# Adding the probabilities of two key tiles on VectorE ahead of the product with ones, in two of four attention layers

### Which function is being tuned?

```python
scores = einsum('bhqd,bhkd->bhqk', q, k) * scale
attn = softmax(scores, axis=-1)            # exp(s - max) / sum over keys of exp(s - max)
out = einsum('bhqk,bhkd->bhqd', attn, v)
out = out.transpose(0, 2, 1, 3).reshape(B, LQ, D) @ W_o   # then bias and residual
```

### What was edited?

In layers 0 and 2, `pv` stands only at every second key tile. Ahead of it a new step `sum` has VectorE add the two probability buffers of the later key tile onto those of the earlier one (two additions of 128x1024), and TensorE multiplies the result by ones. `pv_half` stays at each key tile. The product with ones of a pair is put after the next group's `pv_half` in layer 0, and before it in layer 2; at the last group it follows at once. Layer 0 has eight probability buffers and layer 2 six, in place of four; the others lie in `wide` and `v`. ScalarE's copy of `num` waits for the last `pv_half` (step `values`) in place of the last `pv`. Layers 1 and 3 keep their order.

```diff
+PAIRED = (0, 2)
...
@@ layer_steps
+    waiting = []
...
-        steps += ([("pv_half", n, u, kt)] if n != 1 else []) + [("pv", n, u, kt)]
-        if kt == L.kt - 1:
-            steps.append(("heads", n, u))
-        if kt == 1 and u and n != 1:
+        if n in PAIRED:
+            steps += waiting if n == 2 else []
+            steps += [("pv_half", n, u, kt)] + ([("values", n, u)] if kt == L.kt - 1 else [])
+            steps += waiting if n == 0 else []
+            waiting = [("pv", n, u, kt)] + ([("heads", n, u)] if kt == L.kt - 1 else []) if kt % 2 else []
+            steps += [("sum", n, u, kt)] if kt % 2 else []
+            steps += waiting if g + 1 == len(groups) else []
+        else:
+            steps += ([("pv_half", n, u, kt)] if n != 1 else []) + [("pv", n, u, kt)]
+            if kt == L.kt - 1:
+                steps.append(("heads", n, u))
+        if kt == (2 if n in PAIRED else 1) and u and n != 1:
             steps.append(("at", n, u - 1))
...
@@ build
+        pt_slots = [pt[:, i] for i in range(PTB)]
+        pt_slots += [wide[:, 0, 2 * i:2 * i + 2, :] for i in range(2)]
+        pt_slots += [v[:, NT + 2 * i:NT + 2 * i + 2, :] for i in range(2)]
...
+        def slots_of(n):
+            return {0: 8, 2: 6}.get(n, PTB)
+
+        def probs(i):
+            n = SCORE_STEPS[i][1]
+            return pt_slots[(i - SINDEX[("score", n, 0, 0)]) % slots_of(n)]
+
+
+        def wait_slot(eng, i):
+            n = SCORE_STEPS[i][1]
+            if i - SINDEX[("score", n, 0, 0)] >= slots_of(n):
+                eng.wait_ge(pv_done, PV_OF[i - slots_of(n)])
+            elif n:
+                eng.wait_ge(pv_done, last_pv(unit_at(n - 1, LAYERS[n - 1].units - 1)))
...
@@ TensorE, pv_half and pv
                         wait_probs(pe, i + 4 // L.heads - 1)
+                        first = kt == 0
+                        if kind == "pv" and n in PAIRED:
+                            i, first = first_score(n, u, kt - 1), kt == 1
+                            if first and u:
+
+                                pe.wait_ge(sums_out, g)
+                            pe.wait_ge(sum_done, N_SUM[("sum", n, u, kt)])
...
-                                last = nc.tensor.matmul(den[rows, 0:L.queries], ones[:, :], p_, start=kt == 0, stop=kt == L.kt - 1)
-                        if kind == "pv":
-                            last.then_inc(pv_done, 1)
+                                last = nc.tensor.matmul(den[rows, 0:L.queries], ones[:, :], p_, start=first, stop=kt == L.kt - 1)
+                        last.then_inc(pv_done if kind == "pv" else half_done, 1)
...
@@ ScalarE
-                        if i >= PTB:
-                            act.wait_ge(pv_done, PV_OF[i - PTB])
-                        nc.scalar.activation(pt[:, i % PTB], score_banks[:, 2 * (i % 2):2 * (i % 2) + 2, :],
+                        wait_slot(act, i)
+                        nc.scalar.activation(probs(i), score_banks[:, 2 * (i % 2):2 * (i % 2) + 2, :],
...
-                    elif kind == "heads":
-                        g = unit_at(n, step[2])
-                        act.wait_ge(pv_done, last_pv(g))
+                    elif kind == "values" or (kind == "heads" and n not in PAIRED):
+                        act.wait_ge(half_done, N_HALF[("pv_half", n, step[2], L.kt - 1)])
...
@@ VectorE
+                    elif kind == "sum":
+                        i = first_score(n, step[2], step[3])
+
+                        dve.wait_ge(half_done, N_HALF[("pv_half", n, step[2], step[3] - 1)])
+                        wait_probs(dve, i + 1)
+                        nc.vector.tensor_tensor(probs(i - 2), probs(i - 2), probs(i), ALU.add)
+                        nc.vector.tensor_tensor(probs(i - 1), probs(i - 1), probs(i + 1), ALU.add).then_inc(sum_done, 1)
```

More of the change, by code:

```diff
@@ L491, in build @@
         exp_done, pv_done = sem("exp_done"), sem("pv_done")
+        half_done, sum_done = sem("half_done"), sem("sum_done")
         down_done = sem("down_done")
@@ L506, in build @@
         N_PV = order(("pv",))
+        N_HALF = order(("pv_half",))
+        N_SUM = order(("sum",))
         N_MLP = {("mlp_out", 0): NT, ("mlp_out", 3): NT + SHARE // P}
@@ L519, in build @@
         for _, n, u, s in SCORE_STEPS:
-            PV_OF.append(N_PV[("pv", n, u, s * LAYERS[n].heads // 4)])
+            kt = s * LAYERS[n].heads // 4
+            PV_OF.append(N_PV[("pv", n, u, kt | 1 if n in PAIRED else kt)])
+        def slots_of(n):
[9 more added lines that the diff above has]
+                eng.wait_ge(pv_done, last_pv(unit_at(n - 1, LAYERS[n - 1].units - 1)))
         def wait_probs(eng, i):
@@ L1143, in _ @@
                                                     vone[:, kt, u // 2, u % 2 * 32:u % 2 * 32 + 32],
-                                                    pt[:, (i + j % 2) % PTB, j // 2, :],
+                                                    probs(i + j % 2)[:, j // 2, :],
                                                     start=kt == 0, stop=kt == L.kt - 1)
@@ L1151, in _ @@
                             wait_moved(pe, ("v", n, L.kt - 1))
+                            if g and not (n in PAIRED and u):
+                                pe.wait_ge(sums_out, g)
                             if g:
-                                pe.wait_ge(sums_out, g)
                                 pe.wait_ge(values_out, values_count(g - 1))
@@ L1158, in _ @@
                         wait_probs(pe, i + 4 // L.heads - 1)
+                        first = kt == 0
+                        if kind == "pv" and n in PAIRED:
+                            i, first = first_score(n, u, kt - 1), kt == 1
+                            if first and u:
+                                pe.wait_ge(sums_out, g)
+                            pe.wait_ge(sum_done, N_SUM[("sum", n, u, kt)])
                         for j in range(4):
-                            rows, p_ = slice(32 * j, 32 * j + 32), in_slot(pt[:, (i + j // L.heads) % PTB], n, j % L.heads)
+                            rows, p_ = slice(32 * j, 32 * j + 32), in_slot(probs(i + j // L.heads), n, j % L.heads)
                             if kind == "pv_half":
                                 f0 = u * P + 32 * j
-                                nc.tensor.matmul(num[rows, 0:L.queries], v_at(n, kt)[:, f0:f0 + 32], p_, start=kt == 0, stop=kt == L.kt - 1)
+                                last = nc.tensor.matmul(num[rows, 0:L.queries], v_at(n, kt)[:, f0:f0 + 32], p_, start=kt == 0, stop=kt == L.kt - 1)
                             else:
-                                last = nc.tensor.matmul(den[rows, 0:L.queries], ones[:, :], p_, start=kt == 0, stop=kt == L.kt - 1)
-                        if kind == "pv":
-                            last.then_inc(pv_done, 1)
+                                last = nc.tensor.matmul(den[rows, 0:L.queries], ones[:, :], p_, start=first, stop=kt == L.kt - 1)
+                        last.then_inc(pv_done if kind == "pv" else half_done, 1)
                     elif kind == "o":
```

### What did one profiled run look like?

One profiled execution on the slowest core, in us unless ns is written; L12 is line 12 of the kernel. 1 busy time (PEld: TensorE's weight loads), 2 busy tenths in 40 slices (PEclk: granted clock), 3 DMA queues, 4 the chain that ended last, 5 costly groups with the idle time before them and its releaser, 6 DMA issues.

```text
span 829.8 us, 10158 instructions; the slowest of 8 cores (806.0 to 829.8 us)
## 1 busy us (share of the span) xinstructions
PE 707.2 (85%) x3648; PEld 451.7 (54%) x3648; DVE 434.4 (52%) x816; ACT 377.3 (45%) x507; POOL 164.8 (20%) x144
## 2 busy tenths in 40 slices
PE   5748999999999968888888886888998589898698
PEld 3536433488888743333332564643356476555597
DVE  3706574257744276576764452665433462662573
ACT  5311364405233317687787343166623214663441
POOL 1413411112110450010231011645101201300100
PEclk9766788877999979899998998799999889999699
DMA  8497500038223521010300146890008955600440
GB/s 230 117 132 129 116 2 2 1 110 229 94 101 105 173 90 52 2 53 7 96 2 2 32 90 118 123 186 7 2 2 142 121 78 159 104 2 1 152 152 26
DMA packets 38479, 69.35 MB, mean 84 GB/s; under 512 B 3358, under 2 KB 6111, under 8 KB 38432
## 3 DMA queue, kind: packets, MB, share of 16 engines
q1 hardware_dynamic: 23120, 38.83, 25.0%
q10 hardware_dynamic: 15312, 29.89, 11.8%
HBM read 40.75 MB, written 0.52 MB: 50 GB/s over the span
## 4 chain that ended last, share of the span: by engine, by line
PE 58%; DMA 13%; DVE 12%; ACT 7%; issue 6%; POOL 2%; SPq 2%; DVEq 0%; ACTq 0%; POOLq 0%
PE bank L963 8%; PE bank L964 7%; PE bank L965 7%; PE score_banks L1112 6%; PE bank L1163 5%; PE bank L1081 5%; PE bank L1165 4%; ACT pt L1316 3%; DMA ks<-part_full 3%; PE bank L1142 3%; PE score_banks L1205 3%; PE score_banks L1206 3%; PE score_banks L1204 3%; DMA w<-in_o 3%; DMA qs<-nm_lo 2%
## 5 line engine op out<-in xcount | busy, mean ns | idle before, releaser
L1316 ACT ACTIVATE pt<-score_banks 128x1024 f32<-128x1024 f32 x160 | 160.1, 1020 | 93.4 <-PE score_banks L1112 79.1
L1491 DVE TENSOR_REDUCE mcol<-score_banks 128x2 f32<-128x1024 f32 x48 | 57.3, 1224 | 69.5 <-PE score_banks L1071 69.0
L1508 DVE TENSOR_REDUCE mcol<-bank 128x1 f32<-128x512 f32 x96 | 64.7, 686 | 52.8 <-PE bank L1081 51.2
L1278 ACT ACTIVATE w_high<-w 128x512 fp32r<-128x512 f32 (+1 forms) x116 | 67.1, 616 | 49.8 <-DMA w<-in_o 15.7
L890 POOL TENSOR_TENSOR part_full<-part_full,part_high 128x512 fp32r<-128x512 f32 (+1 forms) x33 | 40.2, 1218 | 249.4 <-ACT part_high L1301 249.4
L1505 DVE CUSTOM_DVE_ANT_0 bank<-bank,wide 128x512 f32<-128x512 f32 x108 | 73.5, 708 | 29.1 <-PE bank L1081 28.5
L963 PE MATMUL bank<-x_high,w_high 128*128 128x512 f32 (+1 forms) x208 | 78.0, 375 | 3.3 <-ACT rden L1338 1.9
L964 PE MATMUL bank<-x_high,w_low 128*128 128x512 f32 (+1 forms) x208 | 76.9, 370 | 0.0
L965 PE MATMUL bank<-x_low,w_high 128*128 128x512 f32 (+1 forms) x208 | 76.4, 367 | 0.0
L700 POOL TENSOR_TENSOR w_low<-w,w_high 128x512 fp32r<-128x512 f32 (+1 forms) x48 | 59.0, 1245 | 73.8 <-ACT w_high L1278 73.5
L1163 PE MATMUL bank<-pt,v 128*32 128x512 f32 (+1 forms) x512 | 59.4, 537 | 1.3 <-ACT pt L1316 0.7
(11 more groups left out here) (167 smaller groups left out, 1304.3 us busy)
## 6 DMA issues: line engine op xcount, KB each, us to landing
ks<-part_high SPq DMA_DIRECT2D x36, 256.0 KB, 5.8
w<-in_up ACTq DMA_DIRECT2D x7, 1024.0 KB, 6.5
w<-in_down ACTq DMA_DIRECT2D x6, 1024.0 KB, 5.4
qs<-part_high SPq DMA_DIRECT2D x20, 256.0 KB, 7.2
ks<-part_full SPq DMA_DIRECT2D x18, 256.0 KB, 7.0
w<-in_o ACTq DMA_DIRECT2D x4, 1024.0 KB, 9.1
w<-in_q ACTq DMA_DIRECT2D x3, 1024.0 KB, 5.6
w<-in_v ACTq DMA_DIRECT2D x3, 1024.0 KB, 5.4
```

The lines of the kernel that those rows point to most:

```text
L1278: nc.scalar.activation(high_of[SLOT[i]][:, c, 0:width(i)], weight_slot(i)[:, c, :], ACT.Copy).then_inc(w_high_done, 1)
L1316: nc.scalar.activation(pt[:, i % PTB], score_banks[:, 2 * (i % 2):2 * (i % 2) + 2, :], ACT.Exp, scale=L.scale).then_inc(exp_done, 1)
L1508: ins = nc.vector.tensor_reduce(col, bank[:, :], AX.X, ALU.max)
```

### What were the times without the change?

| | |
|---|---|
| time, median of 3 runs | 820.25 us (817.96 to 823.56) |
| the profiled execution's own time | 831.58 us |
| its span, slowest core | 829.8 us (cores 806.0 to 829.8) |
| granted TensorE clock, mean by core | 0.891 to 0.926 |
| TensorE matmul busy | 707.2 us, 85% |
| VectorE busy | 434.4 us, 52% |
| ScalarE busy | 377.3 us, 45% |
| GpSimd busy | 164.8 us, 20% |

### What was expected?

The prediction took TensorE to set the pace where the change acts. 18.5 us saved on products with ones, less 6 us for early sums and 3 us for last ones, gave 9.5 us saved: 810.5 us, range 803 to 818 us.

### Did it help?

The edit cost 3.2% of the run time.

The change made the kernel slower: 847.89 us median (843.4 to 854.25, 4 runs) against 821.9 us for the kernel before on the same chip (817.96 to 825.29, 4 runs), a ratio of 1.032 with the interval 1.024 to 1.041.

A forecast was written before the change was run, and what follows sets the result against it.

The forecast's parts named there:

- TensorE sets the pace there: Layer 0's attention: TensorE is busy 9.16 us of the 10 us from 108 us, all 10 us from 138 us.
- Half of the products with ones is 18.5 us: Layers 0 and 2: halving TensorE's multiplications by ones, 20.3 and 16.7 us, saves 10.2 + 8.4 = 18.5 us.
- A sum of two additions takes at most 2.8 us: VectorE, eight sums a layer: at most 2.8 us each, 22 us a layer, estimated from a 693 ns 128x512 instruction.
- Ten early sums lose 0.6 us each, 6 us: Busy early groups: sums ahead of maxima, TensorE only two ring banks ahead; some 0.6 us lost each, 6 us.
- The last sum of each layer costs 1.5 us: End of each layer: nothing hides the last sum; about 1.5 us more than the halved ones give, 3 us for both.
- The rival named in the prediction: Early groups: VectorE becomes the pace, ten sums cost 2.5 us each, about 828 us; no chance of its own given.
- The additional buffers keep ScalarE from waiting: Extra buffers: they keep ScalarE from waiting for the later release and give nothing themselves.

### Why was the prediction wrong?

The kernel was predicted at 810.5 us (803 to 818) and took 847.89 us.

**The main cause.** VectorE works through its list of steps in order, and in layers 0 and 2 the additions stand in it ahead of maxima that TensorE is waiting for, with only two ring banks between them. The change took the two attention stages (first product with v to last output addition, medians of the eight cores) from 70.0 to 79.5 us and from 71.9 to 85.2 us. With the additions cut to one column and all else left as in the change, they fell to 67.0 and 69.7 us. With the additions put into the unchanged kernel, where nobody needs them, they rose to 85.7 and 83.1 us (84.3 in place of 85.7 us on the four cores that held no lower clock throughout). So the change without the additions' length gains 3.0 + 2.2 = 5.2 us, the length costs 12.5 + 15.5 = 28.0 us, and the difference is the 22.8 us by which the stages grew. The kernels' times differ by 26.0 us (847.89 - 821.9). The kernel with short additions and the one with additions alone ran on another chip, where the stages outside the two attentions agreed within 2.6 us.

**TensorE sets the pace there: right.** In the kernel before it was busy 66.7 of 70.0 us and 66.9 of 71.9 us.

**Half of the products with ones is 18.5 us: mis-sized.** TensorE's busy time fell by 5.1 and 4.4 us when the additions were short, 9.5 us in all, and 3.7 us of it came back as idle time (5.5 in place of 3.4 us, 6.3 in place of 4.7 us), and the stages gained 5.2 us (each figure a median by itself). One reason is the core that was read: on the slowest core of the kernel before the clock in layer 0 was 0.80, and the products with ones were 20.3 us; on a core at 0.99 they were 16.65 us. Another is that groups overlap: in the kernel with short additions eight records of a product with v began at 114.42 us and the ones at 115.31 us, 0.89 us apart, while each group counted as 1.04 to 1.06 us busy. A group's busy time is then more than what the engine gains without it.

**A sum of two additions takes at most 2.8 us: right only while GpSimd is quiet.** Most of the additions took 1.22 us. Those that ran beside GpSimd's TENSOR_TENSOR took up to 2.3 us, as the rows under the last heading show, and the sums came to 23.2 us in layer 0 and 26.6 us in layer 2 on the slowest core, against at most 22 us in the forecast. In layer 2 this hit the first three sums, which took 3.4 to 4.2 us, and the longest wait of TensorE stands behind the longest of them:

```profile
576.91 2.02 DVE L1566 TENSOR_TENSOR pt<-pt,wide 128x1024 f32<-128x1024 f32 x1
...
577.80 2.25 POOL L939 TENSOR_TENSOR at<-at,rden 128x512 f32<-128x512 f32 x1
578.86 2.28 DVE L1567 TENSOR_TENSOR pt<-pt,wide 128x1024 f32<-128x1024 f32 x1
...
581.88 0.77 PE L1113 MATMUL bank<-ks,qs 97*128 97x512 f32 x1 [3.49 <-DVE mcol L1545]
```

**Ten early sums lose 0.6 us each, 6 us: the step that failed.** The prediction named the right wait, a sum ahead of maxima with two ring banks between, but took its price from no row. VectorE's idle time in a stretch is not room for the additions: VectorE is idle while TensorE multiplies, and is asked for maxima when TensorE comes to score matmuls. A sum of 2.4 us and more just ahead of them makes TensorE wait up to 1.9 us in layer 0 and 3.5 us in layer 2. The idle time that the additions' length added was 14.0 - 5.5 = 8.5 us in layer 0 and 16.0 - 6.3 = 9.7 us in layer 2, 18.2 us against the 9 us that the forecast had for early and last sums together. With the slower matmuls told below, the whole cost was the 28.0 us.

**The last sum of each layer costs 1.5 us: from no row, and not measured apart.** All waits of the ones for a sum came to 2.3 us (1.4 + 0.9) in layer 0 and 4.3 us (2.6 + 1.7) in layer 2 on the slowest core, the last ones among them.

**What was left out: the clock.** As many matmuls took 65.9 us with the whole additions in place of 61.6 us with short ones in layer 0, and 69.2 in place of 62.5 us in layer 2, at granted clocks of 0.91 in place of 0.95 and 0.88 in place of 0.97. So some 4.3 + 6.7 = 11.0 of the 28.0 us are work that ran slower after the stalls (medians of idle and busy time do not add up exactly to those of the stages). In slices of 2 us the clock in both stages of the change went between 1.00 and 0.50 on all eight cores; none held the 0.81 that some cores of the kernel before held through a stage.

**The rival named in the prediction**, VectorE as the pace of the early groups, came nearest. Its cost, ten sums at 2.5 us and 3 us for the last ones, is 28 us, as measured, but in part by luck: it had no clock in it, and 11.0 us came from there. Its time of 828 us (its own terms add up to 829.75 us) was too short because it still counted 18.5 us as saved, where 5.2 us came.

**The additional buffers keep ScalarE from waiting: wrong in layer 2.** With six buffers, exponentials waited for the product with ones of an earlier pair, 31.2 us of ScalarE's idle time in seven waits on the slowest core. Of TensorE's waits in that stage 2.5 us (1.3 + 1.2) are for exponentials, so it cost far less than the additions.

**Placing the additions between the maxima does not mend it.** With one addition behind the first and one behind the second maximum of the next group, layer 0 took 77.0 us and layer 2 92.1 us (79.5 and 85.2 us in the change): TensorE's waits for maxima in layer 2 fell to 0.3 us on the slowest core, and those of the ones for the sum rose to 20.1 us. Whether a longer ring of banks or another engine for the additions would help wasn't tried.

### What carries over to other kernels?

Before work is moved to an engine that looks half idle, look at who waits for that engine's next result and how many buffers lie between: an instruction is free only if it is shorter than the slack of what stands behind it. Time one instruction alone in the old kernel, put in where nobody needs it; here that showed a loss of some 26 us in the two stages without any of the rest. And size a saving on an ordinary core, from the starts of neighbouring groups rather than from a group's busy time on the slowest one.

### What did the runs show of the hardware?

Stalls cost twice. The busy time by stretch around the stall at 111 to 115 us of the kernel after (stretch and length, busy us and records of TensorE, its weight loads, VectorE, ScalarE and GpSimd, granted clock, DMA share, GB/s):

```profile
106.00:111.00 5.00, 4.50 (x23) 2.00 (x19) 2.82 (x5) 3.35 (x5) 0.00 (x0) 1.00 0.00 0
111.00:115.00 4.00, 1.47 (x4) 0.78 (x4) 4.00 (x6) 2.79 (x4) 0.00 (x0) 0.73 0.00 0
115.00:119.00 4.00, 4.00 (x19) 0.87 (x19) 1.84 (x4) 0.00 (x0) 0.00 (x0) 0.50 0.00 0
```

TensorE was busy 1.47 of 4 us, and in the next 4 us, with no idle time, the granted clock was 0.50, the lower of its two levels (1.2 GHz), where it had been 1.00 (2.4 GHz). The Trainium skill's page "TensorE: Matmul & The Clock Gate", under "What's actually happening", says that the clock is gated by how busy the array has been; this trace agrees, with the 1.94 us that a product of eight records took at 115.16 us in place of 1.06 us.

VectorE and GpSimd held each other up. In order of time, the kernel after:

```profile
129.14 1.27 POOL L972 TENSOR_TENSOR at_low<-at,at_high 128x512 fp32r<-128x512 f32 x1 [7.09 <-ACT at_high L1282]
...
145.94 1.23 DVE L1566 TENSOR_TENSOR wide<-wide,v 128x1024 f32<-128x1024 f32 x1 [0.26 <-ACT v L1354]
...
146.43 1.85 POOL L972 TENSOR_TENSOR at_low<-at,at_high 128x512 fp32r<-128x512 f32 x1 [4.72 <-ACT at_high L1282]
147.08 2.29 DVE L1567 TENSOR_TENSOR wide<-wide,v 128x1024 f32<-128x1024 f32 x1
```

The first addition took 1.23 us, though GpSimd's subtraction began in the middle of it; the subtraction took 1.85 us, in place of the 1.27 us at 129.14 us, where VectorE is idle; and the second addition, of the same size, began while the subtraction was under way and took 2.29 us. The Trainium skill's page "SBUF — State Buffer", under "Who interferes with whom", says that a VectorE instruction with two SBUF inputs contends with a GpSimd instruction that reads SBUF; these durations agree.
